# Attention: the diagonal maximum scores read two overlapping key ranges per tile, and their mask matmul has 32 columns instead of 128

## The diff under test

For a diagonal item with w > 128, each of the four matmuls of the score group now reads its own keys. The 32 queries of tile `row` need the keys up to the end of their own 32 x 32 diagonal block, w - 128 + 32 + row of them. The matmul still streams w columns, as two ranges of w/2 keys: one from the start, one that ends at that last key; the two overlap, by 96 - row keys. The output is written in w columns as before; some keys stand in it twice, which a maximum doesn't notice. The last 32 columns of each tile are its own diagonal block, so the mask matmul of a tile has only these 32 columns and reads the matching 32 x 32 piece of identity and table.

Items with w = 128 and those off the diagonal go the old way.

```diff
+            def up_to(keys, row, w):
+
+                return bass.AP(keys.tensor, keys.offset, (keys.ap[0], (w // 2 - P + VC + row, 2), (1, w // 2)))
+
             def max_item(t, n):
...
-                    ins = in_tiles(ring[k % NB][:, x * w:(x + 1) * w], ops[s][0:KR, a, mp, i * P:(i + 1) * P],
-                                   ops[s][0:KR, a, 2 + mp, c * GN:c * GN + w], stop=not diag)
+                    out, of, keys = ring[k % NB][:, x * w:(x + 1) * w], ops[s][0:KR, a, mp, i * P:(i + 1) * P], ops[s][0:KR, a, 2 + mp, c * GN:c * GN + w]
+                    if diag and w > P:
+                        for row in range(0, P, VC):
+                            nc.tensor.matmul(out[row:row + VC], of[:, row:row + VC], up_to(keys, row, w), start=True, stop=False, tile_position=(0, row))
+                        for row in range(0, P, VC):
+                            ins = nc.tensor.matmul(out[row:row + VC, w - VC:w], C["identb"][:, row:row + VC], C["mask"][:, row:row + VC],
+                                                   start=False, stop=True, tile_position=(0, row))
+                        continue
+                    ins = in_tiles(out, of, keys, stop=not diag)
                     if diag:
                         ins = in_tiles(ring[k % NB][:, (x + 1) * w - P:(x + 1) * w], C["identb"][:], C["mask"][:], start=False)
```

## The computation

```python
q1, q2 = heads(x @ Wq1), heads(x @ Wq2)          # 8 batches, 16 heads, 1024 rows, d = 16
k1, k2, v = heads(x @ Wk1), heads(x @ Wk2), heads(x @ Wv)
causal = jnp.tril(jnp.ones((S, S), dtype=bool))
s1 = jnp.einsum('bhqd,bhkd->bhqk', q1, k1) * scale
s2 = jnp.einsum('bhqd,bhkd->bhqk', q2, k2) * scale
a1 = softmax(jnp.where(causal, s1, -inf))
a2 = softmax(jnp.where(causal, s2, -inf))
out = jnp.einsum('bhqk,bhkv->bhqv', a1 - lam * a2, v)
```

## The kernel as it stood

| | |
|---|---|
| median of three runs | 3471.86 us |
| the profiled execution | 3472.03 us |
| its span in the trace | 3470.3 us |
| TensorE busy in the whole span | 3177.1 us, 92% |
| VectorE | 2699.3 us, 78% |
| ScalarE | 2333.4 us, 67% |
| GpSimd | 1788.3 us, 52% |
| mean granted TensorE clock | 0.96 of full speed |

### One profiled run, no edit

One profiled execution on the slowest core, in us unless ns is written; L12 is line 12 of the kernel. 1 busy time (PEld: TensorE's weight loads), 2 busy tenths in 40 slices (PEclk: granted clock), 3 DMA queues, 4 the chain that ended last, 5 costly groups with the idle time before them and its releaser, 6 DMA issues. The chain is left out here.

```text
span 3470.3 us, 116948 instructions
## 1 busy us (share of the span) xinstructions
PE 3177.1 (92%) x46878; PEld 2150.8 (62%) x46878; DVE 2699.3 (78%) x5989; ACT 2333.4 (67%) x4989; POOL 1788.3 (52%) x3252
## 2 busy tenths in 40 slices
PE   8989899999999999999999998999998959969960
PEld 6766455555555555555555555888877746648850
DVE  7867899999999999999999972666655538845558
ACT  5655587778787788778887775777755546625533
POOL 1441377777777777777777774111101015647761
PEclk9999899999999999999999999999999979989985
DMA  7797533333333333333333312222251133336667
GB/s 240 238 262 235 89 85 82 85 77 81 82 84 84 77 82 83 85 82 78 81 86 84 80 36 96 92 78 82 66 166 50 61 103 104 118 130 189 195 196 268
DMA packets 380534, 396.79 MB, mean 114 GB/s; under 512 B 121368, under 2 KB 294424, under 8 KB 377816
## 3 DMA queue, kind: packets, MB, share of 16 engines
q1 hardware_dynamic: 366264, 351.46, 36.5%
q0 software_dynamic: 13728, 37.83, 3.0%
HBM read 230.29 MB, written 157.25 MB: 112 GB/s over the span
## 5 line engine op out<-in xcount | busy, mean ns | idle before, releaser
L837 ACT ACTIVATE att_p<-att_st 128x512 f32<-128x512 f32 (+3 forms) x3072 | 1328.3, 492 | 389.5 <-PE att_st L743 358.9
L923 DVE TENSOR_REDUCE att_mcol<-att_ring 128x1 f32<-128x512 f32 (+1 forms) x2048 | 1233.5, 649 | 124.3 <-PE att_ring L743 116.5
L743 PE MATMUL att_st<-att_ops_more 99*32 99x512 bf16 (+3 forms) x9216 | 679.2, 327 | 6.0 <-DMA att_ops_more<-att_mpart 4.1
L743 PE MATMUL att_ring<-att_ops_more 96*32 96x512 bf16 (+3 forms) x9216 | 650.4, 328 | 2.0 <-DMA att_va_more<-values 1.2
L909 POOL TENSOR_SCALAR_AFFINE_SELECT att_p<-att_p 128x512 f32<-128x512 f32 x512 | 325.5, 636 | 372.0 <-ACT att_p L837 362.9
L790 PE MATMUL att_pv<-att_p,att_va_more 128*32 128x512 f32 (+3 forms) x4608 | 474.8, 485 | 4.3 <-POOL att_p L909 2.4
L743 PEld LDWEIGHTS att_st<-att_ops_more 99*32 99x32 bf16 x9216 | 246.7, 97 | 293.0 <-ACT att_p L837 110.5
L743 PE MATMUL att_ring<-c_mask,c_identb 128*32 128x128 bf16 x8192 | 413.9, 221 | 0.0
L743 PEld LDWEIGHTS att_ring<-att_ops_more 96*32 96x32 bf16 x9216 | 252.4, 97 | 133.2 <-issue 40.4
L743 PEld LDWEIGHTS att_ring<-c_mask,c_identb 128*32 128x32 bf16 x8192 | 228.3, 98 | 82.1 <-issue 14.5
L743 PE MATMUL att_st<-att_ops 99*32 99x512 bf16 (+3 forms) x3072 | 230.8, 328 | 6.8 <-DMA att_ops<-att_mpart 6.7
(11 more groups left out here) (299 smaller groups left out, 6659.5 us busy)
## 6 DMA issues: line engine op xcount, KB each, us to landing
att_ops_more<-parts SPq DMA_DIRECT2D x1152, 64.0 KB, 3.0
parts<-prj_pt SPq DMA_DIRECT2D x128, 384.0 KB, 3.2
att_ops<-parts SPq DMA_DIRECT2D x384, 64.0 KB, 2.9
moe_work<-moe_rows SPq DMA_DIRECT2D x79, 261.0 KB
values<-prj_vs SPq DMA_DIRECT2D x16, 1024.0 KB, 6.7
heads<-att_ofin SPq DMA_DIRECT2D x128, 128.0 KB, 2.7
ffn_os<-heads SPq DMA_DIRECT2D x16, 1024.0 KB, 4.9
moe_work<-x SPq DMA_DIRECT2D x32, 512.0 KB, 4.3
```

What stands on the lines that cost most here:

```text
L743: ins = nc.tensor.matmul(out[row:row + VC], stationary[:, row:row + VC], moving, start=start, stop=stop, tile_position=(0, row))
L837: act.activation(pr[:, g % R, b, off:GN], stp[(t * NST + n) % NS][:, off:GN], ACT.Exp, scale=SCALE).then_inc(exp_done, 1)
L923: ins = v.tensor_reduce(to[:, h, c, i % HB if c else i:(i % HB if c else i) + 1], of[:, 0:w], AX.X, ALU.max)
```

## Timing with the edit

The kernel now needs 1.1% less time.

The changed kernel takes 3433.69 us in the median (3429.21 to 3434.62, four runs); the kernel before, on the same chip, 3471.79 us (3468.96 to 3472.17). The ratio is 0.9888, with a 95% interval from 0.9877 to 0.9900: faster by 38.1 us. The forecast was 3425, a gain of 46.9 us on the 3471.86 known then; the range up to 3447 holds the result.

The account below looks back on a forecast made before the run. TensorE's streamed columns were taken to bound the attention. 62 pairs x 22 mask groups = 1364, at 34.7 ns saved each, gave 47.3 us off 3472.0, so 3425 us, range 3412 to 3447.

Parts of the forecast that it names:

- What bounds the kernel: In the steady attention, time is TensorE's streamed columns, 0.412 ns each; its own two waits total 1.5 us in 1100.
- The mask group: Each score group's mask, cut from 128 to 32 columns: 24 ns instead of 58.7, between 19 and 29, saving 34.7 ns.
- Which groups count: Of 24 mask groups per pair, 22 shorten the time; two before the turn to the next pair do not.
- The pair's end: At the turn between pairs, the gap before the first score group grows about 0.07 us, behind ScalarE's four exponentials.
- The transposes: Sign in the changed profile: the transpose of L763 every 26.3 us, with VectorE at 94 to 95% in steady stretches.
- The two ranges at nothing: In 24 diagonal score groups per pair, reading two key ranges, different in each tile, was priced at 0.
- the rival of the common operand: Diagonal score groups slow down when four tiles stream different keys; at half speed 3661 us; chance of slower 0.08.
- The one by which a mask group gets no cheaper: Four weight loads taking turns at 14.7 ns each set the mask group's 58.7 ns; 3472 us, no gain, chance 0.08.
- The floor of 25 ns: Consecutive matmuls start at least about 25 ns apart; per mask group 3426 us; per instruction 100 ns a group.
- The rival of the neighbours: 8.7 loads per pair waiting for ScalarE or VectorE take back 34.7 ns each, 19 us; 3444 us, chance 0.20.
- the one sentence that no wait is added on any queue: Across all queues, the change adds or moves no wait, DMA or instruction; only 24 mask groups per pair get narrower.

Follow-up runs that it names:

- the scaling at step 1: GpSimd's scaling of finished sums moved ahead of a pair's second masking instead of the third: changed kernel 3419.40 us, again 3412.96 us; kernel before 3464.34 us.
- the run with the mask of 128: Changed kernel with its two key ranges kept but the mask group put back from 32 to 128 columns: 3471.64 us, ratio 0.9993 to the kernel before.
- the first profile: Profile of the changed kernel from its first four runs, against the kernel before on the same chip: median 3433.69 us, ratio 0.9888.
- two steps: Changed kernel with GpSimd's scaling of finished sums ahead of a pair's first masking instead of the third: 3449.24 us, ratio 0.9920 to the kernel before.

## Looking back

### Why the prediction was right, and where it was off

**What bounds the kernel: right.** Taking columns from TensorE made the kernel faster, and taking the rest of the masks away did so again. But the view of the waits was read too lightly. Two waits for a DMA, 1.5 us in 1100, were passed over as nothing. They were the tip: the weight loads of `att_st` waited 20 times, 6.8 us, for the same DMA, mostly under matmuls that still streamed, at half of the turns. So says this row of the waits of before (17 of the 20):

```profile
PEld att_st L743 <- DMA att_ops_more<-att_mpart: 5.6, 17, 1.5
```

A wait of 1.5 us that is only just covered is a lead of nothing; I asked for no other wait than those for ScalarE and VectorE whether their cover would hold.

**The mask group: size off, upper bound right by luck.** The bounds 19 and 29 ns held, the choice in the middle did not: 28.6 ns, the upper end. The 29 was a sum of the columns' 19 ns and 10 ns of a load that isn't hidden. By that sum 48 columns would have made 35 ns; they made 29.1. The group has a floor and not an extra, and that the sum came out at the floor for 32 columns is luck. A saving of 30.0 ns in place of 34.7 would be 1364 x 4.7 = 6.4 us less.

**Which groups count: off, the other way.** 22 of 24 were counted. Between the two kernels with the scaling at step 1, every stretch from one probability group to the next that holds mask groups is shorter, by 0.03 us for one, 0.06 for two, 0.10 for three, so all 24 count. From before to changed the rest fell by 0.773 us or 32.2 ns for each, of which 30.0 are behind the mask group itself and some 2 in the groups around it. The forecast had 22 x 34.7 = 0.763 us. The two errors nearly cancel.

**The pair's end: right in kind, a little less in size.** Forecast was a gap longer by 0.07 us behind ScalarE's four exponentials. With the scaling at step 1 it grew by 0.079 (0.121 to 0.200), but 0.05 of that is what turns without a wait for the DMA show; the rest is the row of maxima, last in 11 turns in place of 4. I counted it as two groups not won rather than as a gap; in the sum it is the same.

The transposes came every 26.51 us in the mean where 26.3 was forecast (the median turn is 26.32, the late ones make the rest), and VectorE stood at 93.6% where 94 to 95 was forecast, for the same reason.

**The two ranges at nothing: right**, shown by the run with the mask of 128. So the rival of the common operand falls. The one by which a mask group gets no cheaper falls by the 28.6 ns.

**The floor of 25 ns** that the prediction cited from the Trainium skill ("TensorE: Matmul & The Clock Gate", "Wait — 56ns, not 53.3ns?"): taken per group it is 3.6 ns under the measured 28.6. Taken per instruction, 100 ns a group, it does not hold here; four matmuls on four tiles start within 28.6 ns.

**The missing term.** The rival of the neighbours had the right form, work beside TensorE that keeps its old pace. That its 19 us come near the 17.3 by which the gaps grew in the first profile is luck. It had the wrong place and the wrong engines: 8.7 small waits per pair for ScalarE and VectorE. These grew in number (316 to 454, 39 to 113) and cost nothing that can be seen: with the scaling at step 1 they are as many, 448 and 115, and TensorE waits 1.2 us in 1100. What was lost was lost at one place per pair, on the way GpSimd, SyncE's queue, DMA. The step that failed is the one sentence that no wait is added on any queue: none was added, but one was uncovered. Of the 0.279 us by which the gap grew, about 0.05 is the forecast one and 0.23 is this, some 14 us.

**What stays open.** Why the landings differ. The gap of the same kernel (0.453, 0.497, 0.660) rises with their mean (2.05, 2.11, 2.38 us) at equal leads, and within one trace the landing of the last transfer goes from 1.7 to over 3 us; but no run changed the landing alone. Nor is it settled what the 5.6 us behind the attention are.

### What to carry to other kernels

When the bound engine is made faster, list every wait that ends at the engine's own steps, covered ones too, by its longest and not by its sum, and follow each back to where its chain begins: a chain of fixed length through other engines and a DMA queue keeps its length when the loop gets shorter, and the lead shrinks by what was won behind the chain's start (here about half). Then shift the chain's start by one step and look at what the shift itself delays; one step here gave back 24 and 30 us, two steps lost it again. And a narrow matmul has a floor: cutting 128 columns to 32 saved 30 ns and not 40, and at 48 the group takes the same within 0.5 ns.

### What the runs showed of the hardware

- A group of four matmuls on four column tiles, with a weight load of its own for each, follows the columns at 128 and above (58.6, 112, 164 and 218 ns for 128, 256, 384 and 512) and stands at 28.6 and 29.1 ns for 32 and 48.
- Four tiles that stream four different bf16 operands, each of two overlapping ranges, are as fast as four on one plain operand: 0.11 us for 256 columns and 0.16 for 384 either way.
- Six small transfers (4 KB each) from SBUF to SBUF take 4.50 us to issue, 0.75 us each, and land 1.8 us after their issue in the median, up to 3.6 us after in the profile of the changed kernel. Twenty-four transfers of 64 KB on the same queue take 13.16 us, 0.55 us each, so bytes don't set the issue time; no run changed the number of transfers:

```profile
1145.34 13.16 SPq L709 DMA_DIRECT2D att_ops<-parts  x24
```
